# A four-layer graph network on eight cores: recurrent round reordered, n input copied by ScalarE, weights loaded first

## The diff under test

- TensorE's list in a round: the score spread comes between the m product and the w products; link products and weight turns come next, then r's and n's inputs, the own graph's products, the picked rows, z's input and the kept part.
- n's input product has its own bank; ScalarE copies it to SBUF, and VectorE's second gate step reads the copy.
- h is relu(x - mean) without rstd; rstd is multiplied into the score and, with the tanh of the score (taken for two graphs at once), into the pick matrix. The own graph's h is scaled separately.
- 1-z is gone: m is (z-1)*n, and the r weights that it meets are negated.
- The GRU runs 8 rounds behind, buffers of the first stages are 6 deep, and the SyncE queue loads the GRU weights ahead of most of x and of adj.

```diff
-UN = 4
+UN = 6
...
-        SUM_AT, TURN_AT, SPREAD_AT, SCALE_AT, CLEAR_AT, WEIGHTS_AT = 9, 10, 16, 20, 9, 22
-        LOW_AT, MASK_AT, CHAIN_AT, EPS_AT, COUNT_AT = 26, 31, 32, 62, 61
-        GRU = 9
+        SUM_AT, TURN_AT, SPREAD_AT, SCALE_AT, CLEAR_AT, WEIGHTS_AT = 9, 10, 16, 17, 9, 22
+        LOW_AT, MASK_AT, CHAIN_AT, EPS_AT, COUNT_AT = 25, 31, 32, 62, 61
+        GRU = 8
...
+            weights(w_nat[:, W_IH:W_IH + 3, :], "L0_gnn_W_ih")
+            weights(w_nat[:, W_HH:W_HH + 3, :], "L0_gnn_W_hh")
             load_x(1)
+            sp.dma_start(w_nat[:, W_0, :], d["L0_gnn_W0"].rearrange("a p k -> (a p) k")).then_inc(s_wload[0], 16)
+            sp.wait_ge(s_wload[0], 16 * 3)
             load_x(2)
-            load_adj(0)
-            load_adj(1)
             load_x(3)
-            load_adj(2)
-            load_adj(3)
+            for i in range(NP):
+                load_adj(i)
...
+            def minus_mean_a(t, p):
+
+                both = slice(t % UN - 1, t % UN + 1)
+                pool.wait_ge(mvA, t + 1)
+                need(pool, hA, t - UN + 1)
+                g_.tensor_tensor(rs_a[:, both, 2:3], mv_a[:, both, 0:1], minus1[:, 0:2].rearrange("p (a b) -> p a b", b=1),
+                                 ALU.mult).then_inc(nmA, 1)
...
-            pipeline(T, [(GRU, gate_z), (GRU + 5, own(rstd_b)),
-                         (1, second(rstd_a)), (3, pool_norm), (0, clear_links),
+            pipeline(T, [(1, second(minus_mean_a)), (GRU, gate_z), (1, second(rstd_a)), (GRU + 5, own(rstd_b)), (3, pool_norm), (0, clear_links),
...
+            def copy_nin(t):
+                act.wait_ge(nin_ps, t + 1)
+                need(act, pre_done, t)
+                a.activation(inn_s[:, :], bN1[:, 0:P], ACT.Copy).then_inc(nin_sb, 1)
+
             def sig_z(t):
 
                 act.wait_ge(z_ps, t + 1)
                 need(act, zo_done, t)
-                need(act, omz_done, t)
+                need(act, m_done, t)
                 if t == 0:
                     act.wait_ge(s_setp, 3)
                 a.activation(z_s[:, :], bZ[:, 0:P], ACT.Sigmoid, bias=z_bias[:, t:t + 1]).then_inc(z_done, 1)
-                act.wait_ge(z_done, t + 1)
-                need(act, m_done, t)
-                a.activation(omz_s[:, :], z_s[:, :], ACT.Copy, scale=-1.0, bias=1.0).then_inc(omz_done, 1)
 
             def tanh_n(t):
...
-                a.activation(h_a[:, u, :], x_res[:, t, :], ACT.Relu, bias=rs_a[:, u, 2:3],
-                             scale=rs_a[:, u, 1:2]).then_inc(hA, 1)
-
-            def tanh_score(t):
+                a.activation(h_a[:, u, :], x_res[:, t, :], ACT.Relu, bias=rs_a[:, u, 2:3]).then_inc(hA, 1)
+
+            def scale_own(t, g):
+                act.wait_ge(rsA, t // 2 + 1)
+                act.wait_ge(hA, t + 1)
+                need(act, xa_ps, t - STRIDE + 1)
+                a.activation(hn_own[:, :], h_a[:, t % UN, :], ACT.Copy, scale=rs_a[:, t % UN, 1:2]).then_inc(hO, 1)
+
+            def tanh_score(t, p):
+
+                both = slice(t % UN - 1, t % UN + 1)
                 act.wait_ge(sc_done, t + 1)
-                need(act, pick_done, t - UN + 1)
-                if t == 0:
-                    act.wait_ge(s_const, 11)
-                a.activation(th[:, t % UN, :], score[:, t % UN, :], ACT.Tanh, scale=rpn[:, 0:1]).then_inc(th_done, 1)
+                need(act, thrA, (t - UN + 1) // 2)
+                if t == 1:
+                    act.wait_ge(s_const, 12)
+                a.activation(th[:, both, :], score[:, both, :], ACT.Tanh, scale=rpn[:, 0:1]).then_inc(th_done, 1)
...
-            pipeline(ROUNDS, [(GRU, chain(sig_r)), (6, chain(tanh_score)), (GRU, chain(sig_z)), (GRU, chain(tanh_n)), (7, chain(copy_xa)), (4, chain(relu_a)),
+            pipeline(ROUNDS, [(GRU, chain(sig_r)), (GRU, chain(copy_nin)), (GRU, chain(sig_z)), (GRU, chain(tanh_n)), (4, chain(second(tanh_score))), (6, chain(copy_xa)), (2, chain(relu_a)), (4, own(scale_own)),
...
+            def tanh_rstd(t, p):
 
                 both = slice(t % UN - 1, t % UN + 1)
                 dve.wait_ge(rsA, p + 1)
-                need(dve, hA, t - UN + 1)
-                v.scalar_tensor_tensor(out=rs_a[:, both, 2:3], in0=mv_a[:, both, 0:1], scalar=-1.0, in1=rs_a[:, both, 1:2],
-                                       op0=ALU.mult, op1=ALU.mult).then_inc(nmA, 1)
+                dve.wait_ge(th_done, p + 1)
+                need(dve, pick_done, t - UN + 1)
+                v.tensor_tensor(thr[:, both, :], th[:, both, :], rs_a[:, both, 1:2], ALU.mult).then_inc(thrA, 1)
 
             def score_a(t):
                 u = t % UN
+                dve.wait_ge(rsA, t // 2 + 1)
                 dve.wait_ge(hA, t + 1)
-                v.scalar_tensor_tensor(out=junk[:, 0, u, :], in0=h_a[:, u, :], scalar=1.0, in1=p_bc[:, :], op0=ALU.mult,
+                v.scalar_tensor_tensor(out=junk[:, 0, u, :], in0=h_a[:, u, :], scalar=rs_a[:, u, 1:2], in1=p_bc[:, :], op0=ALU.mult,
                                        op1=ALU.mult, accum_out=score[:, u, :]).then_inc(sc_done, 1)
...
-                v.tensor_scalar(pick[:, u, :], iota[:, :], cnt[:, u, :], th[:, u, :], ALU.is_equal, ALU.mult).then_inc(pick_done, 1)
+                v.tensor_scalar(pick[:, u, :], iota[:, :], cnt[:, u, :], thr[:, u, :], ALU.is_equal, ALU.mult).then_inc(pick_done, 1)
...
-                v.scalar_tensor_tensor(out=hn_s[:, :], in0=bN[:, P:2 * P], scalar=bcol[:, 5:6], in1=r_s[:, :],
+                v.scalar_tensor_tensor(out=hn_s[:, :], in0=bN0[:, 0:P], scalar=bcol[:, 5:6], in1=r_s[:, :],
                                        op0=ALU.add, op1=ALU.mult).then_inc(hn_done, 1)
 
             def gate_n2(t):
                 dve.wait_ge(hn_done, t + 1)
                 need(dve, n_done, t)
-                v.scalar_tensor_tensor(out=pre_s[:, :], in0=bN[:, 0:P], scalar=bcol[:, 2:3], in1=hn_s[:, :],
+                dve.wait_ge(nin_sb, t + 1)
+                v.scalar_tensor_tensor(out=pre_s[:, :], in0=inn_s[:, :], scalar=bcol[:, 2:3], in1=hn_s[:, :],
...
-                v.tensor_tensor(m_s[:, :], omz_s[:, :], n_s[:, :], ALU.mult).then_inc(m_done, 1)
+                v.scalar_tensor_tensor(out=m_s[:, :], in0=z_s[:, :], scalar=1.0, in1=n_s[:, :], op0=ALU.subtract,
+                                       op1=ALU.mult).then_inc(m_done, 1)
...
-                v.tensor_tensor(w_s[:, (t + 1) % 2, :], m_s[:, :], zw_s[:, :], ALU.add).then_inc(w_ready, 1)
+                v.tensor_tensor(w_s[:, (t + 1) % 2, :], zw_s[:, :], m_s[:, :], ALU.subtract).then_inc(w_ready, 1)
...
-            pipeline(ROUNDS, [(GRU, chain(gate_n)), (2, chain(second(mean_rstd_a))), (GRU + 6, own(mean_rstd_b)), (GRU, chain(gate_n2)), (6, chain(rank)), (0, chain(stats_a)),
-                             (GRU, chain(new_m)), (1, chain(aggregate_a)), (GRU, chain(new_w)),
-                             (6, chain(picks)), (5, chain(score_a)),
+            pipeline(ROUNDS, [(GRU, chain(gate_n)), (GRU, chain(gate_n2)), (5, chain(rank)), (0, chain(stats_a)),
+                             (GRU, chain(new_m)), (0, chain(aggregate_a)), (GRU, chain(new_w)), (4, chain(second(tanh_rstd))),
+                             (5, chain(picks)), (3, chain(score_a)), (GRU + 6, own(mean_rstd_b)),
...
             def gru_in_n(t):
+                need(pe, nin_sb, t)
                 if t == 0:
                     pe.wait_ge(s_setp, 3)
-                need(pe, pre_done, t)
-                add(bN[:, 0:P], w_t[:, W_IH + 2, :], xa_s[:, t % XN, 0, :], True).then_inc(n_gi, 1)
+                add(bN1[:, 0:P], w_t[:, W_IH + 2, :], xa_s[:, t % XN, 0, :], True).then_inc(nin_ps, 1)
...
-                    add(bR[:, 0:P], w_t[:, W_HH, :], m_s[:, :]).then_inc(r_ps, 1)
+                    if t == 1:
+                        pe.wait_ge(s_neg, 1)
+                    add(bR[:, 0:P], whr_neg[:, :], m_s[:, :]).then_inc(r_ps, 1)
 
             def gru_state_w(t):
 
                 pe.wait_ge(w_ready, t + 1)
-                add(bN[:, P:2 * P], w_t[:, W_HH + 2, :], w_s[:, t % 2, :]).then_inc(n_ps, 1)
+                add(bN0[:, 0:P], w_t[:, W_HH + 2, :], w_s[:, t % 2, :], True).then_inc(n_ps, 1)
...
-            pipeline(ROUNDS, [(GRU, chain(gru_state)), (GRU, chain(gru_state_w)), (GRU - 1, chain(gru_in_r)), (6, chain(spread)),
-                             (7, chain(pick_rows)), (1, prep_chains), (GRU - 1, chain(gru_in_z)), (GRU - 1, chain(gru_in_n)),
+            pipeline(ROUNDS, [(GRU, chain(gru_state)), (5, chain(spread)), (GRU, chain(gru_state_w)), (5, turn_weights1),
+                             (0, prep_turns), (0, turn_weights2), (1, prep_chains), (0, count_chains), (0, fold_weights),
+                             (GRU - 1, chain(gru_in_r)), (GRU - 1, chain(gru_in_n)),
                              (GRU + 1, own(turn_w)), (GRU + 2, own(layer0)), (GRU + LATE, but_last(turn_h)), (GRU + 8, last(turn_h)),
-                             (0, prep_turns), (0, count_chains), (0, fold_weights), (GRU - 1, chain(gru_kept)),
```

(86 more changed lines are left out.)

22 lines of the change are left out of this document (9 added, 13 removed).

## The computation

```python
def gru_cell(h, xin):                        # h, xin: 128 x 128
    i_r, i_z, i_n = split(xin @ W_ih.T + b_ih)
    h_r, h_z, h_n = split(h @ W_hh.T + b_hh)
    r, z = sigmoid(i_r + h_r), sigmoid(i_z + h_z)
    n = tanh(i_n + r * h_n)
    return (1.0 - z) * n + z * h
def step(W, inp):                            # 64 steps, one after the other
    x, A = inp                               # x = relu(layernorm(x)), 128 x 128
    vals, idx = top_k(x @ pool_p / norm(pool_p), 128)
    W_new = gru_cell(W, x[idx] * tanh(vals)[:, None])
    return W_new, A @ (x @ W_new)
x = x + scan(step, W0, (h, adj))             # layer 0
x = x + child_sum_recurrence(h, adj)         # layer 1, sequential over nodes
x = x + gin_mlp(h, adj)                      # layer 2
x = x + layernorm_graph_conv(h, adj)         # layer 3
```

## The kernel as it stood

| | us |
|---|---|
| median of 3 runs | 295.26 (294.44 to 295.85) |
| the profiled execution's own time | 293.42 |
| its span, slowest core (core 6) | 291.5 |
| PE busy in 100 to 140 us | 40.00 of 40 |
| DVE busy in 100 to 140 us | 36.83 of 40 |
| ACT busy in 100 to 140 us | 38.59 of 40 |
| POOL busy in 100 to 140 us | 18.03 of 40 |

### One profiled run, no edit

How to read it: one execution, slowest core, us unless ns; L and a number is a source line. 1 busy time by engine, 2 the same in 40 slices (tenths; PEclk the granted TensorE clock), 3 DMA queues, 4 the chain that set the end, 5 groups by cost and what they waited for, 6 DMA issues and landing times. The chain is left out here.

```text
span 291.5 us, 7960 instructions; the slowest of 8 cores (280.7 to 291.5 us)
## 1 busy us (share of the span) xinstructions
PE 269.6 (92%) x2095; PEld 253.1 (87%) x2095; DVE 218.8 (75%) x1061; ACT 211.0 (72%) x763; POOL 94.9 (33%) x209
## 2 busy tenths in 40 slices
PE   6799999999999999999999996699899899896994
PEld 5599998999899999999999995599899799885883
DVE  2479999999899999899999873356455555576595
ACT  1469898998799999999999784555364565442873
POOL 3336444345636544353444121100000000031681
PEclk9999999999999999999999999999999999997999
DMA  5888000310200000000000000000000000000002
GB/s 143 209 211 208 1 3 1 82 26 16 64 2 2 2 2 3 0 4 0 3 1 3 0 3 1 0 2 0 15 11 0 9 16 2 14 9 3 1 2 80
DMA packets 18910, 8.44 MB, mean 29 GB/s; under 512 B 4373, under 2 KB 18856, under 8 KB 18856
## 3 DMA queue, kind: packets, MB, share of 16 engines
q1 hardware_dynamic: 17892, 7.35, 10.4%
q10 hardware_dynamic: 964, 0.46, 0.7%
HBM read 6.37 MB, written 1.05 MB: 25 GB/s over the span
## 5 line engine op out<-in xcount | busy, mean ns | idle before, releaser
L1180 PE MATMUL bank<-xa_s,w_t 128*128 128x128 f32 x384 | 69.2, 288 | 0.6 <-DVE pre_s L899 0.3
L1180 PEld LDWEIGHTS bank<-xa_s,w_t 128*128 128x128 f32 x384 | 57.9, 201 | 2.2 <-DVE pre_s L899 1.0
L507 POOL TENSOR_TENSOR zw_s<-z_s,w_s 128x128 f32<-128x128 f32 x64 | 29.2, 456 | 69.5 <-ACT z_s L618 69.3
L1180 PE MATMUL bank<-w_s,w_t 128*128 128x128 f32 x258 | 44.3, 296 | 0.0
L1180 PEld LDWEIGHTS bank<-w_s,w_t 128*128 128x128 f32 x258 | 34.3, 194 | 1.4 <-DVE w_s L913 0.2
L632 ACT ACTIVATE h_a<-x_res,rs_a 128x128 f32<-128x128 f32 x64 | 30.8, 483 | 5.8 <-DVE rs_a L866 5.8
L742 ACT ACTIVATE r<-bank 128x128 f32<-128x128 f32 x40 | 11.1, 277 | 32.0 <-PE bank L1180 32.0
L893 DVE SCALAR_TENSOR_TENSOR hn_s<-bank,bcol,r_s 128x128 f32<-128x128 f32 x64 | 22.3, 348 | 11.2 <-ACT r_s L609 5.8
L1180 PE MATMUL bank<-m_s,w_t 128*128 128x128 f32 x126 | 26.9, 295 | 0.1
L535 POOL TENSOR_TENSOR x_res<-x_res,h_own 128x256 f32<-128x256 f32 x4 | 2.9, 750 | 73.4 <-DMA h_own<-h_rows 73.4
L468 POOL TENSOR_TENSOR rs_a<-rs_a,mhalf 128x2 f32<-128x2 f32 x32 | 25.7, 804 | 2.5
(11 more groups left out here) (210 smaller groups left out, 755.2 us busy)
## 6 DMA issues: line engine op xcount, KB each, us to landing
x_res<-in_x_dram SPq DMA_DIRECT2D x15, 256.0 KB, 6.2
adj_s<-in_adj_dram SPq DMA_DIRECT2D x4, 128.0 KB, 8.1
adjn_scr<-low_s SPq DMA_DIRECT2D x1, 512.0 KB, 3.6
out_dram<-o_s SPq DMA_DIRECT2D x4, 128.0 KB, 2.3
h_own<-h_rows SPq DMA_DIRECT2D x24, 16.0 KB, 1.8
x_res<-in_x_dram SPq DMA_DIRECT2D x2, 128.0 KB, 3.7
w<-in_L_gnn_W_dram SPq DMA_DIRECT2D x2, 128.0 KB, 2.3
w_nat<-in_L_gnn_W_ih_dram ACTq DMA_DIRECT2D x1, 192.0 KB, 5.0
```

The source lines that it names most:

```text
L507: g_.tensor_tensor(zw_s[:, :], z_s[:, :], w_s[:, t % 2, :], ALU.mult).then_inc(zo_done, 1)
L1180: return mm(out_, l, r, start=start, stop=True, skip_group_check=True)
```

## Measured

The kernel now needs 1.6% more time.

| | before | after |
|---|---|---|
| median, us | 294.97 (4 runs) | 300.1 (299.21 to 301.33, 4 runs) |
| ratio to before | 1 | 1.0162, 95% interval 1.0117 to 1.0207 |
| span of the profiled execution, slowest core (core 6) | 291.5 | 297.4 |

The kernel became slower by 1.6%. The forecast was 285 us.

A forecast was written before the change was run, and what follows sets the result against it. The prediction had the change act on the recurrent chain's 64 rounds, 2.54 us each: 295.3 - 7 (rounds) - 3.5 (start) = 284.8 us. It predicted 285 us, between 278 and 292, with chance 0.88 of faster.

The forecast's parts named there:

- An SBUF-fed step takes 288 ns where the PSUM-fed one takes 349, so 0.06 us is gained: Second VectorE gate step, reading a copy in SBUF instead of PSUM: about 0.06 us gained a round.
- About 0.1 us a round was holding up m's product on TensorE: TensorE's queue before m's product: spread (0.12 us) and links (0.16 us) move away, of which about 0.1 us a round counted.
- The spread ahead of the w products pushes h_n back by 0.1 us: TensorE: the spread delays the h_n product by about 0.1 us, with the first VectorE step already close to waiting.
- The net of 0.11 us: Recurrent chain: net gain taken as 0.11 us a round, about 7 us over 63 rounds.
- The start, 3.5 us: Before the first r sigmoid (17.4 us): GRU weights first, h not waiting for GpSimd's power, chain a round sooner; 3.5 us less.
- The path to slower: Spread's 0.14 us delay reaches z, zw on GpSimd comes late; 63 rounds give +9, less 3.5: 300 us; slower 0.07.
- The layers after the chain are untouched: Layers behind the recurrent chain: the change does not touch them, so no term in the sum.

## Review

### Why the prediction was wrong

The prediction was 285 us, the measured time 300.1 us against 294.97 before. It took 0.11 us off each of the 63 rounds, but a round grew by 0.114 us, from 2.543 to 2.657. The main cause is VectorE: the changed kernel gave it more to do between the new state w and the first gate step (r times the h_n product), and let the second gate step (which adds n's input) read two SBUF tiles while GpSimd multiplied z by w. The first stretch, from the r sigmoid to the first gate step, grew by 0.095 us a round, 6.0 us in all; the one from the second gate step to the tanh by 0.069 us, 4.3 us. The runs took these apart one after the other: with n's input product moved behind z's on TensorE a round took 2.629 us and the kernel 296.49; with the second gate step reading PSUM too, 2.577 and 294.44; with the product of tanh and rstd (128x2 elements) moved from VectorE to GpSimd as well, 2.501 and 291.33, with a round below the 2.543 us of the kernel before. These times are 1.005, 0.995 and 0.981 of the kernel before as it ran beside each. The steps of the prediction that failed are the 0.06 us that it took as gained by the SBUF copy, which in fact lost time, and the VectorE work of the move of rstd, which it put at nothing.

Step by step:

- **"An SBUF-fed step takes 288 ns where the PSUM-fed one takes 349, so 0.06 us is gained": wrong.** The row for 288 ns had a constant as its scalar; the gate step has a scalar from a tile. When the change gave the score step a tile scalar, with the same tiles in SBUF, it went from 288 to 346 ns. The gate step took 349 ns from PSUM and 350 to 354 ns from SBUF where z*w did not stretch it. The comparison read one difference (the memory) where the rows had two.
- **The clash with GpSimd: missed.** With both inputs in SBUF, 21 of 64 gate steps ran over 420 ns, up to 646; each of them started between 0.04 us ahead of z*w and 0.17 us behind its start; those that started 0.05 us or more ahead kept 350 ns and stretched z*w from 457 to as much as 612. Reading n's input from PSUM, with only the wait that frees its bank changed besides, made all 64 take 350 to 352 ns and took a round from 2.629 to 2.577 us. The Trainium skill, "SBUF — State Buffer", section "Who interferes with whom", says that a VectorE instruction with two SBUF inputs contends with a GpSimd instruction that reads SBUF, and that the port pair the two share is an exclusive lock. The traces agree that one waits for the other: all 21 stretched gate steps ended 0.15 us after z*w, and z*w kept its usual 0.45 to 0.46 us in these rounds.
- **VectorE's list: missed, and the largest term.** The prediction counted only a help at the start (h no longer waits for the power on GpSimd) and did not price the two costs of the move of rstd on VectorE: a product that holds the pick back by 0.25 us every second round, and 0.06 us on the score. Before, VectorE stood idle for 5.9 us in all ahead of 40 first gate steps, 0.15 us each, and that was all the room there was. In the 31 rounds with the product the first gate step came 0.580 us behind the r sigmoid, in the other 32 0.471. With rstd back in relu (PSUM read kept, score still two rounds ahead of the spread) the time from r sigmoid to the first gate step fell from 0.525 to 0.425 us and the round from 2.577 to 2.514.
- **"About 0.1 us a round was holding up m's product on TensorE": mis-sized, and the gain did not reach the round.** TensorE's queue did get shorter: the weight load for m's product came 0.346 us behind m and not 0.404. But the r sigmoid then started 0.588 us behind that load and not 0.544, in 21 rounds (7 before) right behind another step of ScalarE. From m to the next r sigmoid only 0.015 us was gained, 0.949 to 0.934.
- **The spread ahead of the w products pushes h_n back by 0.1 us: it did not bind here.** VectorE waited for the h_n product ahead of 3 first gate steps (1.6 us in all), and before ahead of 16 (4.0 us). In the 17 rounds without an extra step on VectorE, the first gate step came 0.381 us behind the r sigmoid, as before (0.382). The order binds when the score is late: with rstd back and the score only one round ahead, TensorE sat idle for 22.3 us ahead of the spread's products and the kernel took 315.47 us. The place of n's input product, another part of the new order, did cost: behind z's, a round took 0.028 us less.
- **The net of 0.11 us: more than its terms.** 0.06 gained, 0.1 gained and 0.1 lost make 0.06 us; for the rest the prediction gives no reason.
- **The start, 3.5 us: right in size.** The first r sigmoid came 4.0 us earlier on core 6 and 3.2 us in the median of the eight cores (17.46 to 14.25). With rstd put back (PSUM read kept) that median rose from 13.75 to 15.35 us, and with 9 rounds behind in place of 8 to 15.53. So the move of rstd gave 1.6 us and the round sooner 0.2; the rest, with the weights first, was not taken apart.
- **The path to slower named z*w coming late: not what happened.** From r sigmoid to z it is 0.51 us in both kernels. The time it gave, 300 us (its terms make 300.6), is the one measured, but by luck: the reason was another.
- **"The layers after the chain are untouched": 2.7 us unexplained.** From the last r sigmoid to the end core 6 took 116.6 us, against 113.9. TensorE's clock may be part of it. Windows behind the last r sigmoid (window, its us, busy us and instructions of PE, PEld, DVE, ACT and POOL, granted clock, DMA share, GB/s), first before, then after:

```profile
185.00:192.00 7.00, 6.29 (x55) 6.07 (x56) 2.81 (x12) 3.71 (x15) 0.00 (x0) 1.00 0.00 0
...
262.00:264.50 2.50, 1.17 (x9) 0.82 (x7) 1.62 (x7) 1.33 (x7) 0.00 (x0) 1.00 0.02 7
264.50:270.50 6.00, 4.81 (x24) 4.46 (x24) 4.06 (x22) 1.40 (x4) 1.58 (x3) 0.72 0.01 1
270.50:291.50 21.00, 16.40 (x108) 14.68 (x108) 14.73 (x68) 13.42 (x37) 12.12 (x18) 1.00 0.11 29
```

```profile
186.00:189.60 3.60, 3.59 (x19) 3.20 (x18) 0.49 (x3) 1.88 (x5) 0.75 (x2) 0.53 0.01 2
...
268.60:274.60 6.00, 3.27 (x25) 2.96 (x25) 4.78 (x25) 1.92 (x5) 2.10 (x3) 1.00 0.00 0
274.60:278.60 4.00, 4.00 (x14) 3.48 (x15) 1.19 (x6) 2.31 (x6) 2.74 (x4) 0.57 0.01 2
278.60:297.40 18.80, 13.95 (x96) 12.55 (x94) 12.76 (x60) 10.74 (x30) 8.86 (x13) 0.94 0.12 33
```

After, core 6 had a stretch at the lower level (1.2 GHz) at the end of the rounds that it did not have before. The next one fell on the first products behind layer 1's sweeps before, when TensorE had been busy for 1.17 of 2.50 us, and about 6 us into them after, when it had been busy for 3.27 of 6.00. On the other cores the time from the last r sigmoid to the end changed by -1.9 to +2.2 us, so it is not steady; no run was made for it, and it stays open.

What also paid: the two gate steps came 0.030 us closer. Before, a step that made -mean*rstd stood between them in 29 rounds, and they started 0.441 us apart there, 0.384 in the others; after, 0.380 in all. With that step back and the score two rounds ahead, such rounds took only 0.392, so the step alone does not explain the gain.

### What to carry to other kernels

When two engines in order share a loop, moving work off one engine's critical stretch needs a price for where it lands: a step of 0.15 us whose result the next step needs cost 0.25 us, and VectorE had 0.15 to spare. Before swapping a PSUM operand of VectorE for an SBUF copy, look at what GpSimd reads at that moment, and take a duration only from a row that has the same operands, scalar included. Time freed in one engine's queue counts only if the next engine can use it: m's product started 0.058 us sooner, and 0.044 of it was lost ahead of the r sigmoid on ScalarE. When undoing one part of a change, look at which waits of the other parts leaned on it.

### What the runs showed of the hardware

- The scalar of VectorE's scalar_tensor_tensor on 128x128 f32 costs time: the score step took 288 ns with a constant and 346 ns with a tile of one value per partition, and 290 ns when the constant was put back, all other operands in SBUF each time.
- When the second gate step and z*w on GpSimd met, the one to stand still was not always the later: the gate step started 0.04 us ahead of z*w in one round and was stretched to 0.65 us, started 0.05 us ahead in another and kept 0.35 us, with z*w at 0.61. All 21 stretched gate steps ended 0.146 to 0.149 us after z*w.
- ScalarE's relu took 391 ns without a scale from a tile and 483 ns with one.
